# Weights laid out by block and partition, and x's first tiles asked for first

**Profile.** The page is one execution under the profiler, slowest core; times in us unless marked ns, Lnnn a source line. Parts: engine busy times, 40 slices in busy tenths (PEclk is TensorE's granted clock), DMA queues, the critical chain, the costliest instruction groups (busy, mean ns, idle before and its releaser), DMA issues.

```text
span 3192.8 us, 62563 instructions; the slowest of 8 cores (3180.0 to 3192.8 us)
## 1 busy us (share of the span) xinstructions
PE 3056.1 (96%) x22360; PEld 1848.7 (58%) x22360; DVE 1400.5 (44%) x2894; ACT 1194.2 (37%) x1793; POOL 415.3 (13%) x369
## 2 busy tenths in 40 slices
PE   4999999899999999998999999999899999999998
PEld 3899999555555555554555555555444444444444
DVE  2445454355545454544545454554233333333332
ACT  1333333155555655554555655556200000000000
POOL 1111000111111111111111111100011111111111
PEclk9999999999999999999999999999999999999999
DMA  9423443457777677797877777641822222222221
GB/s 196 117 98 129 119 100 74 44 83 126 129 138 120 122 136 128 126 211 149 148 126 127 125 127 130 123 84 44 287 93 93 106 93 79 93 93 106 93 78 55
DMA packets 228260, 370.88 MB, mean 116 GB/s; under 512 B 108864, under 2 KB 184640, under 8 KB 198656
## 3 DMA queue, kind: packets, MB, share of 16 engines
q0 software_dynamic: 159312, 212.36, 39.0%
q1 hardware_dynamic: 68656, 154.52, 14.0%
HBM read 340.63 MB, written 78.91 MB: 131 GB/s over the span
## 4 chain that ended last, share of the span: by engine, by line
PE 88%; DVE 4%; issue 3%; SPq 3%; DMA 2%; ACT 1%; another core or an unknown queue 0%; DVEq 0%; ACTq 0%
PE psA L347 14%; PE psB L683 14%; PE psA L656 13%; PE psB L492 9%; PE psB L589 7%; PE psA L571 6%; PE psA L569 6%; PE psB L456 5%; PE psB L520 4%; PE psB L435 3%; SPq L1193 1%; PE psB L361 1%; PE psB L368 1%; PE psB L671 1%; PE psB L478 1%
## 5 line engine op out<-in xcount | busy, mean ns | idle before, releaser
L1113 ACT ACTIVATE ptpool<-psA 128x1024 bf16<-128x1024 f32 (+2 forms) x640 | 573.3, 896 | 550.8 <-PE psA L571 546.2
L347 PE MATMUL psA<-ln1T,wa_bf 128*128 128x256 bf16 x4096 | 476.0, 275 | 14.5 <-DMA wa_bf<-wqa 12.9
L683 PE MATMUL psB<-f_g,ln2T 128*128 128x512 bf16 x2048 | 452.7, 382 | 6.6 <-DMA f_g<-f_s 5.3
L656 PE MATMUL psA<-act,otp 128*128 128x512 bf16 x2048 | 453.5, 380 | 1.1 <-ACT otT L1102 1.1
L347 PEld LDWEIGHTS psA<-ln1T,wa_bf 128*128 128x128 bf16 x4096 | 402.1, 99 | 64.5 <-issue 15.4
L569 PE MATMUL psA<-QnT,KnT 128*128 128x512 bf16 (+3 forms) x1280 | 438.7, 348 | 0.0
L571 PE MATMUL psA<-QpeT,kpeT 65*128 65x512 bf16 (+3 forms) x1280 | 433.5, 349 | 0.0
L492 PE MATMUL psB<-act,wqbnh 128*128 128x512 bf16 x1536 | 395.9, 380 | 18.8 <-DVE QnT L842 14.0
L589 PEld LDWEIGHTS psB<-Vh,ptpool 128*128 128x128 bf16 x4352 | 288.6, 98 | 136.3 <-issue 48.2
L589 PE MATMUL psB<-Vh,ptpool 128*128 128x129 bf16 x4352 | 353.2, 220 | 10.0 <-DVE ptpool L909 3.2
L683 PEld LDWEIGHTS psB<-f_g,ln2T 128*128 128x128 bf16 x2048 | 201.4, 98 | 252.6 <-issue 14.6
(11 more groups left out here) (105 smaller groups left out, 3088.1 us busy)
## 6 DMA issues: line engine op xcount, KB each, us to landing
acc_f<-fac POOLq DMA_DIRECT2D x128, 1024.0 KB, 8.5
xs<-x SPq DMA_DIRECT2D x32, 1024.0 KB, 7.2
xr<-x SPq DMA_DIRECT2D x32, 1024.0 KB, 4.9
out<-xr SPq DMA_DIRECT2D x32, 1024.0 KB, 3.8
ot_s<-otT SPq DMA_DIRECT2D x32, 512.0 KB, 4.8
otp<-ot_s SPq DMA_DIRECT2D x15, 1024.0 KB, 7.6
wqbnh<-wqb POOLq DMA_DIRECT2D x32, 384.0 KB, 8.5
wo_s<-wo POOLq DMA_DIRECT2D x16, 512.0 KB, 6.4
```

What stands on the lines that cost most here:

```text
L347: ins = e.matmul(out=psA[:, bo + 256 * half:bo + 256 * half + 256], lhsT=wa_v[:, kb, co:co + 128], rhs=ln1T[gi % 2][:, kb * 256:(kb + 1) * ...
L656: ins = e.matmul(out=psA[:, g * 512:(g + 1) * 512], lhsT=ot[:, hh, (i % 2) * 128:(i % 2) * 128 + 128], rhs=wo_v[:, g, hh, :], start=(hh == ...
L683: ins = e.matmul(out=psB[:, g * 512:(g + 1) * 512], lhsT=ln2T[i % 2][:, kb * 128:(kb + 1) * 128], rhs=f_g[g][:, kb * 512:(kb + 1) * 512], ...
L1113: e.activation(out=ptpool[:, po:po + w], in_=psA[:, so:so + w], func=AF.Exp).then_inc(s_pt, 1)
```

**Timings so far.**

| what | value |
|---|---|
| three timed runs, us | 3194.57, 3377.7, 3662.86 (median 3377.7) |
| the profiled execution, us | 3194.36 |
| its span on the slowest core, us | 3192.8 |
| TensorE matmuls busy | 3056.1 us, 96% |
| VectorE, ScalarE, GpSimd busy | 44%, 37%, 13% |
| GpSimd's DMA queue | 159312 packets, 212.36 MB |
| SyncE's DMA queue | 68656 packets, 154.52 MB |
| TensorE's wait for the first x tile | 34.7 us, once |
| TensorE's waits for Wqa in SBUF | 12.9 us, 3 times |
| TensorE's waits for the mixed factors in SBUF | 5.3 us, 2 times |

**Computes.**

```python
x = x + attn(layernorm(x))      # per sequence of 2048 x 2048
x = x + ffn(layernorm(x))

def attn(h):
    q   = rmsnorm(h @ Wqa, q_a_ln_w) @ Wqb          # Wqa 2048x1536, Wqb 1536x(16*192)
    ckv = h @ Wkva                                  # Wkva 2048x576
    kv  = rmsnorm(ckv[..., :512], kv_a_ln_w) @ Wkvb # Wkvb 512x(16*256)
    # 64 of 192 columns of q, and ckv[..., 512:], get rotary embedding
    o = causal_softmax(q @ k.T * 192**-0.5) @ v     # per head
    return o @ Wo                                   # Wo 2048x2048

def ffn(h):                                         # factors 8x2048x2048
    return einsum('btd,rde->bte', h, factors) / sqrt(8) + bias
```

**Patch.** The host lays each weight out so that what one partition of one block receives is one run in DRAM: 16 KB for a block of 256 columns of Wqa, where it was 16 runs of 1 KB. The same is done for Wkva (now two blocks with a semaphore each), for a head's parts of Wqb and Wkvb (the two 64-column parts of a pair of heads are one transfer now), for Wo and its bf16 copy in DRAM, and for the two norm weights. In SBUF `wa_bf` is held block by block instead of row by row of all 2112 columns. SyncE asks for x's first two tiles ahead of the constants, and GpSimd waits for the first x tile before it asks for the first weights.

```diff
-    wqa = nc.dram_tensor("wqa", [D, QL], F32, kind="ExternalInput")
-    wqb = nc.dram_tensor("wqb", [QL, NH * (DN + DR)], F32, kind="ExternalInput")
-    wkva = nc.dram_tensor("wkva", [D, KVL + DR], F32, kind="ExternalInput")
-    wkvb = nc.dram_tensor("wkvb", [KVL, NH * (DN + DV)], F32, kind="ExternalInput")
-    wo = nc.dram_tensor("wo", [NH * DV, D], F32, kind="ExternalInput")
+    wqa = nc.dram_tensor("wqa", [6, 128, 16 * 256], F32, kind="ExternalInput")
+    wqbn = nc.dram_tensor("wqbn", [NH, 128, 12 * 128], F32, kind="ExternalInput")
+    wqbp = nc.dram_tensor("wqbp", [NH // 2, 128, 12 * 128], F32, kind="ExternalInput")
+    wkva0 = nc.dram_tensor("wkva0", [128, 16 * 256], F32, kind="ExternalInput")
+    wkva1 = nc.dram_tensor("wkva1", [128, 16 * 320], F32, kind="ExternalInput")
+    wkvb = nc.dram_tensor("wkvb", [NH, 128, 4 * 256], F32, kind="ExternalInput")
+    wo = nc.dram_tensor("wo", [4, 128, NH * 512], F32, kind="ExternalInput")
...
+    def weight(u, kb, c):
+        base, run = unit_at(u)
+        return wa_bf[:, base + run * kb + c:base + run * kb + c + 128]
...
-        if gi == 0 and u != 1:
-            e.wait_ge(s_wa[0 if u == 0 else u - 1], 16)
+        if gi == 0:
+            e.wait_ge(s_wa[u], 16)
...
     def sync_program(e):
+        sync_x1(e, 0)
+        sync_x1(e, 1)
         e.dma_start(out=ident[:], in_=identc[:]).then_inc(s_const, 16)
...
-        e.dma_start(out=qlnw[:], in_=qln[:].rearrange("(a p) -> p a", p=128),
-                    allow_slow_non_contiguous=True).then_inc(s_const, 16)
+        e.dma_start(out=qlnw[:], in_=qln[:]).then_inc(s_const, 16)
...
     def sync_proj(e):
-        sync_x1(e, 0)
-        sync_x1(e, 1)
...
     def gpsimd_program(e):
-        e.dma_start(out=wa_v[:, :, 1536:2112],
-                    in_=wkva[:].rearrange("(k p) c -> p k c", p=128)).then_inc(s_wa[0], 16)
+        e.wait_ge(s_x[0], 16)
+        e.dma_start(out=wa_bf[:, 0:4096], in_=wkva0[:]).then_inc(s_wa[0], 16)
+        e.dma_start(out=wa_bf[:, 4096:9216], in_=wkva1[:]).then_inc(s_wa[1], 16)
         for j in range(6):
-            e.dma_start(out=wa_v[:, :, 256 * j:256 * (j + 1)],
-                        in_=wqa[:, 256 * j:256 * (j + 1)].rearrange("(k p) c -> p k c", p=128)
-                        ).then_inc(s_wa[j + 1], 16)
+            base, run = unit_at(2 + j)
+            e.dma_start(out=wa_bf[:, base:base + 4096], in_=wqa[j]).then_inc(s_wa[2 + j], 16)
...
         for g in range(4):
-            e.dma_start(out=wo_v[:, g],
-                        in_=wo_s[:, g * 512:(g + 1) * 512].rearrange("(h p) c -> p h c", p=128)
-                        ).then_inc(s_wo[g], 16)
+            e.dma_start(out=wo_v[:, g], in_=wo_s[g].rearrange("p (h c) -> p h c", c=512)).then_inc(s_wo[g], 16)
...
-        e.dma_start(out=wqbn_h[n % 2][:].rearrange("p (a c) -> p a c", c=128),
-                    in_=wqb[:, h * 192:h * 192 + 128].rearrange("(a p) c -> p a c", p=128)
-                    ).then_inc(s_wh[n % 2], 16)
+        e.dma_start(out=wqbn_h[n % 2][:], in_=wqbn[h]).then_inc(s_wh[n % 2], 16)
+        e.dma_start(out=wkvb_h[n % 2][:], in_=wkvb[h]).then_inc(s_wh[n % 2], 16)
```

More of the change, by code:

```diff
@@ L63, in build_nc @@
     x_in = nc.dram_tensor("x", [NSEQ, S, D], F32, kind="ExternalInput")
-    wqa = nc.dram_tensor("wqa", [D, QL], F32, kind="ExternalInput")
-    qln = nc.dram_tensor("qln", [QL], F32, kind="ExternalInput")
-    wqb = nc.dram_tensor("wqb", [QL, NH * (DN + DR)], F32, kind="ExternalInput")
-    wkva = nc.dram_tensor("wkva", [D, KVL + DR], F32, kind="ExternalInput")
-    kvln = nc.dram_tensor("kvln", [KVL], F32, kind="ExternalInput")
-    wkvb = nc.dram_tensor("wkvb", [KVL, NH * (DN + DV)], F32, kind="ExternalInput")
-    wo = nc.dram_tensor("wo", [NH * DV, D], F32, kind="ExternalInput")
+    wqa = nc.dram_tensor("wqa", [6, 128, 16 * 256], F32, kind="ExternalInput")
+    qln = nc.dram_tensor("qln", [128, 12], F32, kind="ExternalInput")
+    wqbn = nc.dram_tensor("wqbn", [NH, 128, 12 * 128], F32, kind="ExternalInput")
+    wqbp = nc.dram_tensor("wqbp", [NH // 2, 128, 12 * 128], F32, kind="ExternalInput")
+    wkva0 = nc.dram_tensor("wkva0", [128, 16 * 256], F32, kind="ExternalInput")
+    wkva1 = nc.dram_tensor("wkva1", [128, 16 * 320], F32, kind="ExternalInput")
+    kvln = nc.dram_tensor("kvln", [128, 4], F32, kind="ExternalInput")
+    wkvb = nc.dram_tensor("wkvb", [NH, 128, 4 * 256], F32, kind="ExternalInput")
+    wo = nc.dram_tensor("wo", [4, 128, NH * 512], F32, kind="ExternalInput")
     fac = nc.dram_tensor("fac", [8, D, D], F32, kind="ExternalInput")
@@ L81, in build_nc @@
     f_s = nc.dram_tensor("f_s", [D, D], BF16, kind="Internal")
-    wo_s = nc.dram_tensor("wo_s", [NH * DV, D], BF16, kind="Internal")
+    wo_s = nc.dram_tensor("wo_s", [4, 128, NH * 512], BF16, kind="Internal")
     ot_s = nc.dram_tensor("ot_s", [NSEQ, NH, 128, S], BF16, kind="Internal")
@@ L133, in build_nc @@
     rs1 = on(ph, "rs1", [128, 2], F32, "right")
-    wa_v = wa_bf[:].rearrange("p (k c) -> p k c", c=2112)
     ph.close()
@@ L192, in build_nc @@
     s_tL = sem("tL"); s_tL_ev = sem("tL_ev")
-    s_wa = [sem(f"wa{i}") for i in range(7)]
+    s_wa = [sem(f"wa{i}") for i in range(8)]
     s_u = sem("u"); s_usq = sem("usq"); s_uev = sem("uev"); s_ck = sem("ck")
@@ L328, in tensor_program, with unit_at @@
         tensor_last(e)
-    def unit_cols(u):
-        return 1536 + 256 * u if u < 2 else 256 * (u - 2)
+    def unit_at(u):
+        return (4096 * u, 320 if u == 1 else 256) if u < 2 else (9216 + 4096 * (u - 2), 256)
+    def weight(u, kb, c):
+        base, run = unit_at(u)
+        return wa_bf[:, base + run * kb + c:base + run * kb + c + 128]
     def tensor_unit(e, gi, u):
@@ L344, in tensor_unit @@
         for half in range(2):
-            co = unit_cols(u) + 128 * half
             for kb in range(16):
                 ins = e.matmul(out=psA[:, bo + 256 * half:bo + 256 * half + 256],
-                               lhsT=wa_v[:, kb, co:co + 128],
+                               lhsT=weight(u, kb, 128 * half),
                                rhs=ln1T[gi % 2][:, kb * 256:(kb + 1) * 256],
@@ L367, in tensor_kpe @@
         for kb in range(16):
-            ins = e.matmul(out=psB[:, 512:768], lhsT=wa_v[:, kb, 1984:2112],
+            ins = e.matmul(out=psB[:, 512:768], lhsT=weight(1, kb, 192),
                            rhs=ln1T[gi % 2][:, kb * 256:(kb + 1) * 256],
@@ L447, in tensor_pe @@
                 e.wait_ge(s_lnr, 4 * n)
-                e.wait_ge(s_wp[pr % 2], 32 * (pr // 2 + 1))
+                e.wait_ge(s_wp[pr % 2], 16 * (pr // 2 + 1))
             elif k == 1:
@@ L1158, in sync_program @@
         e.dma_start(out=maskT[:], in_=tmaskc[:]).then_inc(s_const, 16)
-        e.dma_start(out=qlnw[:], in_=qln[:].rearrange("(a p) -> p a", p=128),
-                    allow_slow_non_contiguous=True).then_inc(s_const, 16)
-        e.dma_start(out=kvlnw[:], in_=kvln[:].rearrange("(a p) -> p a", p=128),
-                    allow_slow_non_contiguous=True).then_inc(s_const, 16)
+        e.dma_start(out=qlnw[:], in_=qln[:]).then_inc(s_const, 16)
+        e.dma_start(out=kvlnw[:], in_=kvln[:]).then_inc(s_const, 16)
         sync_proj(e)
@@ L1255, in gpsimd_program @@
             e.wait_ge(s_u, 64 + 4 * j)
-            e.dma_start(out=wo_s[j * 128:(j + 1) * 128, :], in_=wo[j * 128:(j + 1) * 128, :]).then_inc(s_wc, 16)
+            rows = slice(32 * (j % 4), 32 * (j % 4) + 32)
+            e.dma_start(out=wo_s[j // 4, rows], in_=wo[j // 4, rows]).then_inc(s_wc, 16)
         e.wait_ge(s_ln1, 2 * NG)
@@ L1318, in gpsimd_weights @@
             e.wait_ge(s_v, 4 * (n - 1))
-        e.dma_start(out=wqbn_h[n % 2][:].rearrange("p (a c) -> p a c", c=128),
-                    in_=wqb[:, h * 192:h * 192 + 128].rearrange("(a p) c -> p a c", p=128)
-                    ).then_inc(s_wh[n % 2], 16)
-        e.dma_start(out=wkvb_h[n % 2][:].rearrange("p (a c) -> p a c", c=256),
-                    in_=wkvb[:, h * 256:(h + 1) * 256].rearrange("(a p) c -> p a c", p=128)
-                    ).then_inc(s_wh[n % 2], 16)
+        e.dma_start(out=wqbn_h[n % 2][:], in_=wqbn[h]).then_inc(s_wh[n % 2], 16)
+        e.dma_start(out=wkvb_h[n % 2][:], in_=wkvb[h]).then_inc(s_wh[n % 2], 16)
     def gpsimd_pe_weights(e, pr):
@@ L1328, in gpsimd_pe_weights @@
             e.wait_ge(s_pe, 4 * (pr - 1))
[L1329 to L1333, removed]
+        e.dma_start(out=wqbp_h[pr % 2][:], in_=wqbp[pr % (NH // 2)]).then_inc(s_wp[pr % 2], 16)
     def gpsimd_mix(e, f, cnt):
@@ L1399 @@
     nc = build_nc()
-    common = {
-        "wqa": np.ascontiguousarray(L0_attn_Wqa),
-        "qln": np.ascontiguousarray(L0_attn_q_a_ln_w),
-        "wqb": np.ascontiguousarray(L0_attn_Wqb),
-        "wkva": np.ascontiguousarray(L0_attn_Wkva),
-        "kvln": np.ascontiguousarray(L0_attn_kv_a_ln_w),
-        "wkvb": np.ascontiguousarray(L0_attn_Wkvb),
-        "wo": np.ascontiguousarray(L0_attn_Wo),
+    lay = np.ascontiguousarray
```

(17 more changed lines are left out.)

**Forecast.** TensorE, busy 96% of the span, sets the end, so only its waits for reloads can pay: 14 us in projection plus 2 us before the last stage, 3194.4 - 16 = 3178 us, range 3155 to 3197.

**Outcome.** About level: a run takes 0.17% less time than it did.

The changed kernel takes 3192.47 us (median of 22 executions) where the kernel before takes 3197.41 (median of 22); the ratio is 0.9983, 95% interval 0.9975 to 0.9992. The ratio leaves out executions with a lowered clock on a whole die, which both kernels have. The profiled execution took 3188.99 us. So the change is worth about 5 us (3 to 8 by the interval), where the forecast of 3178 us took 16 off the profiled execution of the kernel before.

The account below looks back on a forecast made before the run.

Parts of the forecast that it names:

- forecast gain of 16: Whole kernel: 14 us from projection's earlier second group plus 2 us from loads before the last stage, 3194.4 to 3178.
- term for projection: Start of projection: last weights land near 79 us, so the second group starts near 84 to 85, 14 us earlier.
- loads before the last stage: Loads ahead of the kernel's last stage: another 2 us gained there.
- the new layout of a head's weights was priced at zero: Heads, after projection's first group: these loads end none of TensorE's long waits, so their new layout gains 0 us.
- The reading of the first group: Projection's start before the change: weights landing near 93.7 us, not x, set the second group's start at 99.0.
- the forecast 25: Projection's start: with x in front, its first tile lands near 9 us and projection starts near 25 us.
- Short runs and long ones share one byte rate: Weight loads at the start: about 340 to 344 GB/s read whatever the run length, so long runs gain little.
- Its other window: Start, 20 to 40 us: 5.5 MB landed, 4.2 of it x and tables, taken as about 340 GB/s read.
- The way to slower: Start: weights held until x landed, sharing with tables and x tiles, land at 100 us; time 3200 us.

**Why the prediction was wrong.**

The main cause: the change wins about 10 us in projection and gives back about 6 in the heads, where the projections of the second sequence are read back from DRAM. A head's weights in long runs land sooner (within 20 us instead of some 40 there), so the transfers that mix the factors, which stand behind them in GpSimd's queue, run on beside the read-back and take DMA time from it. With only a head's weights put into the new layout the kernel took 1.0026 times as long as before (1.0011 to 1.0042), and its heads 1595.8 us instead of 1590.8. With the whole change but these weights left in the old layout it took 0.9964 (0.9945 to 0.9984), with the whole change 0.9983 (0.9975 to 0.9992); these two intervals overlap. Of the 11 us that are missing from the forecast gain of 16, about 6 are this loss, 4 a term for projection that was too large, and 2 loads before the last stage that gained nothing.

- **The step that failed most: the new layout of a head's weights was priced at zero, because their loads end none of TensorE's long waits.** The reason given is true: neither kernel has a long wait for these weights. But they share a queue with the mixing of the factors. In the kernel before, the short runs of one head held a transfer of the mixing for 27 to 36 us on every core, just while the second sequence came back; that delay cost nothing, and only four transfers of the mixing started during the read-back, for which TensorE does wait. In the changed kernel the gap is gone, six or seven start, the read-back takes 75 us instead of 71, TensorE's waits for it rise from 3.8 to 7.2 us a core, and the heads take 6 us more. With the mixing left out of the two heads around the read-back (14 and 15) in the changed kernel and done later, the read-back takes 54 us, these waits are 0 on all cores, the heads take 1584.6 us instead of 1596.8, and the kernel takes 0.9942 of before (0.9922 to 0.9961).
- **The waits cost more than they last.** They are 7.2 of the 12.2 us that the mixing beside the read-back costs the changed kernel. The rest is the clock. On the slowest core the granted clock of the 20 us windows from 1400 us on is 0.97, 0.94 and then 0.83 of the 2.4 GHz level, part of each being spent at 1.2 GHz in and behind the waits; without the mixing it is 1.00 there. Counting time at 1.2 GHz as half lost, an estimate from the clock's records in the heads, 4.5 us a core are gone, against none without the mixing; 7.2 + 4.5 comes near the 12.2. The kernel before pays in the same way, 3.8 + 2.6 us where its heads are 6.2 us longer than 1584.6. One of its cores never waits for the read-back, and its heads take 1584.7 us.
- **The reading of the first group held.** It said that the arrival of the weights, not x, sets the start of the second group. In the changed kernel the first unit starts at 28.3 us, the later ones wait for weights, and the second group starts 4 us after the last weights land near 83.8. That projection starts at 28.3 and not at the forecast 25, though the first x tile is there at 7, comes from a constant that lands at 12.8 and that the first layer norm waits for; it cost nothing at the end.
- **The term for projection, 14 us, was a little too large.** The second group starts 11 us earlier and projection's last matmul 9.8. The forecast put the last weights at 79 us, from 23.6 MB at 340 GB/s. From 10 to 83.8 us the same count of bytes gives 320 GB/s.
- **"Short runs and long ones share one byte rate" was wrong, and that the term came out near is luck.** The forecast took the 172 GB/s that landed from 60 to 80 us in the kernel before for weights nearly all, and doubled them for the cast. By queue, 1.04 of the 3.44 MB were an x tile, which is not cast: 289 GB/s were read, not 344. Its other window, from 20 to 40 us with more of x in it, read 320 by the same count (4.57 + 2 x 0.92 MB), not 340. In the changed kernel the window from 60 to 80 us read 334. So long runs raised the rate by about 15%, and the 340 that was misread from short runs happens to be near that of long ones. With 289 GB/s the same sum would have put the last weights near 92 us, hardly earlier than before. Over the whole load it is the same: with only the new order put into the kernel before (x ahead of the constants, weights asked for after x's first tile), the 17.3 MB of weights took from 7.5 to 95.5 us, 197 GB/s; in the changed kernel, from 7.3 to 83.8, 226 GB/s. That order alone gained nothing: projection's last matmul started at 595.3 us, and the kernel took 0.9984 of before (0.9964 to 1.0004).
- **The layout alone does not gain in projection either, which the forecast did not see.** With the new layout and the old order (constants ahead of x, weights asked for at once) the kernel took 3209.09 us, 1.0041 of before, and projection's last matmul started at 604.8 us instead of 595.5. Weights landed by 75.5 us, but the first x tile waited until 37.0 and the third until 75.7, each behind a transfer of weights, and projection started at 56. Putting x first is what makes the fast loads usable. The Trainium skill, in "DMA: Bandwidth & Descriptors", section "Queues, rings and completion order", says that each DMA engine goes round between the queues that have work for it, a whole packet at a time. By that rule a queue with longer packets gets the larger share; the first x tile at 37.0 us beside long runs, against 28.2 beside short ones, agrees, and no run here shows the rule itself.
- **The 2 us for loads before the last stage did not come.** From the end of the heads to the end of the span it is 938.3 us before and 937.7 after.
- **The way to slower, weights held back until 100 us, did not happen with long runs.** With the same order and short runs it nearly did (95.5).

Still open: with the mixing left out of the same two heads, the kernel before gains 3 to 4 us (ratio 0.9989, 0.9977 to 1.0000) where its heads promised 6. The interval reaches 7 us, so this may be noise; that its stages lose those 6 us is not shown.

**What to carry to other kernels.**

A transfer that no engine waits for may still be the brake on another that takes the DMA time of a third; before making it faster, look which transfers follow it in its queue and what comes in beside them. If two queues feed the start of a kernel, the layout of one and the order of both belong together: here either alone gained nothing in the stage that they feed. Before a rate is read from a window, look which queue moved the bytes. Background work that can be done at any time is best kept out of the one stretch in which TensorE waits for DMA.

**What the runs showed of the hardware that was not expected.**

- A queue's run length sets another queue's latency: x's first tile was there at 28.2 us beside weights in short runs, and at 37.0 beside weights in long ones, though asked for at 3.4 us instead of 7.75. In the second case the two queues landed one transfer each in turn, whatever its size: eight of weights, and 0.2 us behind each of them a constant, a table or a tile of x. In the changed kernel the third and fourth tile of x took 19.9 and 24.6 us to land, where they took 8.7 and 10.2 before.
- A transfer of 2 KB can hold the whole start. The norm weight of 512 f32 values, read one value at a time, kept SyncE's queue issuing for 4.8 to 6.4 us; laid out by partition, for 0.43 to 0.56. VectorE waits for it before the first layer norm: with the order alone that norm starts at 23.7 us, 17 us after x's tile; in the changed kernel at 13.1, still 6 us after it. When it lands hangs on the layout and on what stands beside it: 19.0 us after its issue with the order alone, 8.6 in the changed kernel, but 24.4 in the new layout with the weights asked for at once.
